# New per-image tables for evictions, squares, statistics and half-position loads in a fused two-layer convolution kernel

## What was changed

Seven table entries move, none of them in the first image's own tables. Output 5 is evicted by VectorE one unit earlier and output 6 by ScalarE one unit earlier; output 15 goes from ScalarE to VectorE, behind unit 15. The square of unit 18 is taken one unit earlier, and the fourth `bn` of group D two units earlier. Three times per image, one load is taken from before one store and put before the next: at outputs 10, 22 and 29 one load is issued instead of two, and at 11, 23 and 30 three.

```diff
-OUT_DVE = {1: [1], 6: [5], 8: [8], 12: [13], 16: [16], 18: [18], 19: [19], 26: [25], 30: [30]}
-OUT_ACT = {1: [0], 2: [2], 3: [3], 4: [4], 7: [6], 8: [7], 10: [9, 10], 11: [11, 12], 14: [14], 15: [15], 18: [17],
-    21: [20], 22: [21, 22], 25: [23, 24], 27: [26], 28: [27, 28], 30: [29]}
+OUT_DVE = {1: [1], 5: [5], 8: [8], 12: [13], 15: [15], 16: [16], 18: [18], 19: [19], 26: [25], 30: [30]}
+OUT_ACT = {1: [0], 2: [2], 3: [3], 4: [4], 6: [6], 8: [7], 10: [9, 10], 11: [11, 12], 14: [14], 18: [17], 21: [20],
+    22: [21, 22], 25: [23, 24], 27: [26], 28: [27, 28], 30: [29]}
...
-    19: [15, 16, 17], 20: [18, 19], 22: [20, 21], 27: [22, 23], 28: [24, 25, 26], 30: [27, 28, 29, 30], 31: [31]}
+    19: [15, 16, 17, 18], 20: [19], 22: [20, 21], 27: [22, 23], 28: [24, 25, 26], 30: [27, 28, 29, 30], 31: [31]}
...
-BN_D = {11: [0], 14: [1, 2], 17: [3, 4], 18: [5, 6], 20: [7]}
+BN_D = {11: [0], 14: [1, 2], 15: [3], 17: [4], 18: [5, 6], 20: [7]}
...
-LOADS_AT = [2, 2, 2, 2, 2, 2, 2, 2, 2, 2, 2, 2, 2, 2, 2, 2, 2, 2, 2, 2, 2, 2, 2, 2, 2, 2, 2, 2, 2, 2, 2, 2]
+LOADS_AT = [2, 2, 2, 2, 2, 2, 2, 2, 2, 2, 1, 3, 2, 2, 2, 2, 2, 2, 2, 2, 2, 2, 1, 3, 2, 2, 2, 2, 2, 1, 3, 2]
```

## What the kernel has to compute

```python
x = x + silu(scale * wavelet(_gn(x)) + shift)     # layer 0
W = softplus(P) * mask + 0.001 * eye              # 256 x 256
x = x + einsum('oi,bihw->bohw', W, _gn(x))        # layer 1
```

## The kernel as it stood

| what | value |
|---|---|
| median of 3 runs | 2159.84 us |
| the profiled execution's own time | 2158.34 us |
| span of its profile | 2156.6 us |
| TensorE busy | 1945.8 us (90%) |
| VectorE busy | 1856.5 us (86%) |
| ScalarE busy | 1724.9 us (80%) |
| GpSimd busy | 1309.4 us (61%) |
| mean granted TensorE clock | 0.968 |
| VectorE evictions (L838) | 135, mean 1281 ns |
| ScalarE evictions (L474) | 377, mean 1105 ns |
| half-position loads, issue to landing | 4.5 us (median) |
| chain that ended last | DVE 38%, PE 17%, ACT 10%, issue 8%, POOLq 8%, DMA 7% |

### Its profile

The page is one execution under the profiler, slowest core; times in us unless marked ns, Lnnn a source line. Parts: engine busy times, 40 slices in busy tenths (PEclk is TensorE's granted clock), DMA queues, the critical chain, the costliest instruction groups (busy, mean ns, idle before and its releaser), DMA issues.

```text
span 2156.6 us, 29670 instructions
## 1 busy us (share of the span) xinstructions
PE 1945.8 (90%) x8776; PEld 865.2 (40%) x8776; DVE 1856.5 (86%) x4347; ACT 1724.9 (80%) x2441; POOL 1309.4 (61%) x1492
## 2 busy tenths in 40 slices
PE   4739899898999989898998989989898998989999
PEld 2314344343434434343443434444343443434444
DVE  8888999989899998989999899999999999998500
ACT  4979879797887979788787878878797897978833
POOL 2248577675866767586676848757685875768000
PEclk9869999999999999999999999999999999999999
DMA  8318788687877878687786878878787887877344
GB/s 331 154 45 295 256 266 287 218 294 236 299 256 264 288 229 298 231 295 256 259 287 226 292 244 285 281 241 281 239 292 254 275 286 237 289 240 264 127 156 156
DMA packets 280931, 539.80 MB, mean 250 GB/s; under 512 B 23872, under 2 KB 24768, under 8 KB 280768
## 3 DMA queue, kind: packets, MB, share of 16 engines
q1 hardware_dynamic: 280768, 537.90, 74.5%
HBM read 269.37 MB, written 268.44 MB: 249 GB/s over the span
## 4 chain that ended last, share of the span: by engine, by line
DVE 38%; PE 17%; ACT 10%; issue 8%; POOLq 8%; DMA 7%; POOL 4%; DVEq 1%; SPq 1%; ACTq 0%
PE mm L387 17%; DVE bnst L733 12%; DVE xs L830 10%; POOLq L605 6%; DMA out_x<-stage 6%; POOL lv L606 4%; DVE stage L838 3%; ACT junk L498 3%; ACT silu L532 3%; ACT stage L474 3%; DVE cpad L744 3%; DVE sm L685 2%; ACT silu L529 1%; DMA xs<-in_x 1%; DVE lhs L887 1%
## 5 line engine op out<-in xcount | busy, mean ns | idle before, releaser
L387 PE MATMUL mm<-xs,lhs 64*128 64x512 f32 x8192 | 1841.3, 602 | 90.7 <-ACT stage L474 52.4
L387 PEld LDWEIGHTS mm<-xs,lhs 64*128 64x128 f32 x8192 | 792.8, 190 | 1055.1 <-issue 887.1
L830 DVE SCALAR_TENSOR_TENSOR xs<-xs,silu 128x1024 f32<-128x1024 f32 x512 | 617.8, 1214 | 82.2 <-ACT silu L529 38.5
L609 POOL TENSOR_TENSOR u<-u,lv 128x512 f32<-128x512 f32 x480 | 610.6, 1272 | 40.1
L733 DVE BATCH_NORM_STATS2 bnst<-xs 128x6 f32<-128x512 f32 x992 | 611.7, 679 | 4.0 <-DMA xs<-in_x 3.5
L498 ACT ACTIVATE junk<-xs 128x1024 bf16<-128x1024 f32 x512 | 538.2, 1051 | 82.6 <-DVE xs L830 60.3
L474 ACT ACTIVATE stage<-mm,bias 128x1024 f32<-128x1024 f32 x377 | 416.4, 1105 | 229.6 <-PE mm L387 184.6
L532 ACT ACTIVATE silu<-xs,pas_b,pas_s 128x1024 f32<-128x1024 f32 x384 | 454.8, 1198 | 65.1 <-DVE pas_b L823 33.7
L606 POOL TENSOR_SCALAR lv<-cpad,cn 128x512 f32<-128x512 f32 x480 | 332.6, 693 | 83.3 <-issue 83.3
L640 POOL TENSOR_SCALAR lv<-xs,cn 128x512 f32<-128x512 f32 x128 | 89.2, 697 | 398.1 <-DMA xs<-in_x 203.4
L529 ACT ACTIVATE silu<-u,acts 128x256 f32<-128x256 f32 x480 | 242.8, 555 | 6.1 <-POOL u L616 5.1
(11 more groups left out here) (83 smaller groups left out, 516.4 us busy)
## 6 DMA issues: line engine op xcount, KB each, us to landing
out_x<-stage SPq DMA_DIRECT2D x512, 512.0 KB, 4.2
xs<-in_x SPq DMA_DIRECT2D x928, 256.0 KB, 4.5
xs<-in_x SPq DMA_DIRECT2D x48, 512.0 KB, 11.7
stage<-in_P_t SPq DMA_DIRECT2D x1, 256.0 KB, 15.5
stage<-in_mask_t SPq DMA_DIRECT2D x1, 256.0 KB, 13.5
stage<-in_eye_t SPq DMA_DIRECT2D x1, 256.0 KB, 12.8
cn<-in_params SPq DMA_DIRECT2D x1, 143.0 KB, 2.3
```

What stands on the lines that cost most here:

```text
L387: last = pe.matmul(mm[m][:, bank * HALF:(bank + 1) * HALF], lhs[lanes, g, out_columns(g, m)], xs[lanes, slot(g, q, wrap), h * HALF:(h + 1) ...
L609: last = pool.tensor_tensor(acc, acc, prod, ALU.add)
L830: dve.scalar_tensor_tensor(out=x1, in0=x1, scalar=1.0, in1=silu[:, (i % 2) * CHUNK:(i % 2 + 1) * CHUNK], op0=ALU.mult, op1=ALU.add, accum_ ...
```

## A guess before measuring

No single engine was taken as the bound, but a chain of waits through TensorE, a load, VectorE and GpSimd's filter. 0.79 - 0.40 = about 0.4 us an image, 6 us for 15 images, gave 2154 us (2145 to 2163).

## On the chip

Change in run time: -0.34%.

The changed kernel takes 2154.41 us, the median of 10 runs (2150.63 to 2158.36), against 2161.13 us for the kernel before in its own 10 runs (2159.66 to 2165.3; the median ahead of the prediction, 2159.84 us, is that of three of these). The ratio is 0.9966 with a 95% interval of 0.9955 to 0.9976: 0.34% or 7.3 us faster (5.2 to 9.7). The profiled execution itself took 2153.92 us, with a span of 2152.1 us.

What follows compares the result with a forecast made beforehand.

Steps and rivals of the forecast that it cites:

- TensorE's wait of 0.79 us for output 5: TensorE's wait for VectorE's eviction behind an add: expected to go, with every output behind it coming 0.79 us sooner.
- The load held back at output 10: Group D's first chunk, issued third behind output 11 instead of second: 0.40 us more an image.
- the later bursts: The load moves at outputs 22, 23, 29 and 30: probably worth nothing.
- Output 15's eviction and group D's fourth statistics: 1.28 and 1.29 us more VectorE work against idle times of 1.30 and 0.99 us; level again by unit 18.
- ScalarE's lighter load: ScalarE loses 1.1 us of work where the chain goes through GpSimd, so that gains nothing.
- The other way to end: Late evictions of 15 and 16, third load a half-load later: 0.4 us an image lost, 2165.8 us; slower had chance 0.17.

## Afterwards

### Why the prediction was right: the eviction of output 5 was the gain, the load table the loss

The main cause of the outcome, 7.3 us less (ratio 0.9966, 0.9955 to 0.9976), is the eviction of output 5, done by VectorE one unit earlier. In the kernel before that eviction stood behind an add of 1.2 us, and TensorE, which has two output buffers, waited for it 0.79 to 1.00 us in each of 15 images; the rest of the image hangs on matmuls behind that wait. With that one table entry changed and nothing else the kernel took 2148.74 us against 2161.30 us before, ratio 0.9942 (0.9922 to 0.9962), 12.5 us less. The rest of the change costs time: with everything changed but the evictions of outputs 5 and 6 the kernel took 2167.48 us against 2163.40 us, 4.3 us more by the ratio (1.0020, 1.0008 to 1.0033). (The change has eight moves, not seven: the evictions of outputs 5, 6 and 15, one square, one set of statistics and three loads.)

Point by point:

- **TensorE's wait of 0.79 us for output 5 goes, and what it releases comes sooner.** Right, and slightly too small. The wait stood at the same output in 15 images (0.79 to 1.00 us, 14.0 us in all), and with the eviction one add earlier it was gone. VectorE had group C's scales, its last work ahead of group D's first chunk, at 43.50 us of an image (from its bias on) instead of 44.68, 1.18 us sooner. It started on group D 0.88 us sooner, and not 1.18, since it then waited for the load in 7 images instead of 1. The eviction alone was worth 12.5 us, or 0.83 us for each of 15 images against the 0.79 forecast. A page's rule bears on this: the Trainium skill, "Perfetto Trace Analysis", section "Optimization Strategy", says that the same gap repeating on the engine that should be saturated can mean that there is not enough SBUF or PSUM for the next tile. The trace agrees that TensorE waited for its output buffer, at the same output in 15 images; here no further buffer was needed, only an eviction one add of 1.2 us earlier.
- **The load held back at output 10 returns 0.40 us an image, 6 us in all, and the later bursts nothing.** The total was right, the size of this term was not. The whole load table alone cost 5.4 us (ratio 1.0025, 1.0014 to 1.0037). The part at outputs 10 and 11 alone cost 2.4 us (1.0011, 1.0000 to 1.0022), so this term was forecast at 6 us where 2.4 us, at most 4.8, was measured. The bursts at 22 and 23 and at 29 and 30, which the forecast put at nothing, may cost about as much again; the runs do not separate it. The mechanism itself shows: VectorE waits for group D's first load in 10 images of 15 instead of 1 when only the loads at outputs 10 and 11 are changed, and starts on it 0.46 us later on the mean. Within the whole change it does not show: there VectorE starts on group D at 44.25 us of an image, and at 44.33 us with the evictions of outputs 5 and 6 alone and the old load table. Where the whole change loses its time to that run is open. The Trainium skill, "DMA: Bandwidth & Descriptors", section "Queues, rings and completion order", says that each DMA engine consumes descriptors in the order of its ring; the rows show the order of issue, in which two loads (0.33 and 0.43 us of issue) now stand ahead of the awaited one, and not the order in which the DMA engines took them up.
- **Output 15's eviction and group D's fourth statistics, put behind VectorE's unit 15, are made good by unit 18, and ScalarE's lighter load gains nothing.** Right within the noise. That part alone, with the square of unit 18 one unit earlier, gave a ratio of 1.0008 (1.0000 to 1.0017), 1.7 us slower (0 to 3.7). VectorE's idle time took the work up, and ScalarE's lighter load bought nothing: a later unit of group A waits for GpSimd's filter, 1.60 us in the image looked at of the kernel after, where it was 0.71 us.
- **The other way to end: the evictions of outputs 15 and 16 come too late for TensorE, the third load of a burst lands late, and 0.4 us an image is lost.** The whole change did not end so, but a piece of it is there: TensorE waited for VectorE's eviction of output 15 in 4 images, 2.1 us in all. With output 15 moved and the eviction of output 5 left late there was no such wait, so it comes with TensorE being earlier. With the evictions of outputs 5 and 6 taken back out a loss was left, 4.3 us.

The forecast sum was 0.79 - 0.40 = 0.4 us an image, 6 us. The parts as measured, 12.1 us gained by the evictions of 5 and 6 together, 5.4 us lost by the load table and 1.7 us lost at unit 15, add to 5.0 us gained; the whole change measured 7.3 us (5.2 to 9.7), and with the parts' own intervals (9.3 to 14.9, 3.0 to 8.0 and 0 to 3.7) the two agree. The prediction of 2154 us lies 0.4 us from the 2154.41 us measured, and that is partly luck, in two ways. Its gain of 6 us was forecast from 2159.84 us, and the kernel before had a median of 2161.13 us in the longer series. And the loads at outputs 10 and 11, priced too high, covered what the later bursts and the work at unit 15, put at nothing, may have cost.

### What to carry to other kernels

When a tensor engine with two output buffers shows the same short wait in every round, look at what the evicting engine does just ahead of the eviction: one 1.2 us instruction moved behind it was worth 12.5 us in 2160 here, because the statistics of the next image stood behind that wait in the tensor engine's program. Test the entries of a rescheduled table one by one: here a single entry was better than the whole set of eight moves, and the load moves alone cost almost half of what it gained. Filling idle time on a busy engine was worth nothing where the chain at that moment ran through another one; the saved time showed up as a longer wait two steps further on.

### What the runs showed of the hardware that was not expected

The time from the issue of the same burst of loads to its data being there differed between images of one execution by more than the effect studied (0.46 us). In the kernel after, three loads began to issue at 189.85 us and group D's first statistics waited 1.60 us until 196.73 us. In a later image the burst began at 946.65 us and the statistics started at 952.43 us with no wait. So the awaited data came 6.9 us after the start of the burst in one image and within 5.8 us in the other.

```profile
189.85 1.31 SPq L304 DMA_DIRECT2D xs<-in_x  x3
```

```profile
196.73 1.29 DVE L733 BATCH_NORM_STATS2 bnst<-xs 128x6 f32<-128x512 f32 x2 [1.60 <-DMA xs<-in_x]
```

```profile
946.65 1.28 SPq L304 DMA_DIRECT2D xs<-in_x  x3
```

```profile
952.43 1.28 DVE L733 BATCH_NORM_STATS2 bnst<-xs 128x6 f32<-128x512 f32 x2
```

A single profile does not price the load table either: the evictions of outputs 5 and 6 alone and the whole change start group D's statistics within 0.08 us of each other (44.33 and 44.25 us of an image, means over 15), while their times differ by 4.8 us of 2161 (ratios 0.9944 and 0.9966).
